# Operand parts stored part-first in device memory, and PE's step of attention A regrouped, in a one-core transformer kernel

## What was changed

All four tensors of parts get the part as their first dimension, in place of the head. A store of one part of one job then goes to 128 consecutive rows of 4 KB, where it went to 8 groups of 16 rows. Loads take the same rows in another stride. In attention A, the order of work in a step is changed on PE, ACT and DVE: PE now has position group 3, content scores low, two turns; content scores high, position group 0 and the tail; two turns; then combine, values and position groups 1 and 2. ACT copies position group 0 between its second and third exponential; DVE copies its position group before its first score half, and the tail between the two halves. The number and the shapes of the instructions on PE, ACT, DVE and POOL stay the same.

```diff
--- before.py
+++ after.py
@@ -54,6 +54,7 @@
 R_BANK = [2, 0, 1, 2]
 T_BANK = [0, 1, 0, 1]
 R_ACT = [0, 1, 2]
+R_MID = 0
 R_DVE = 3
 R_FIRST = 3
 HB = 4
@@ -110,10 +111,10 @@
 
 
 
-        qu_d = nc.dram_tensor("qu_parts", (H, PARTS * HD, S), BF16).ap()
-        qv_d = nc.dram_tensor("qv_parts", (H, PARTS * HD, S), BF16).ap()
-        k_d = nc.dram_tensor("k_parts", (H, PARTS * HD, S), BF16).ap()
-        pos_d = nc.dram_tensor("pos_parts", (H, PARTS * HD, S), BF16).ap()
+        qu_d = nc.dram_tensor("qu_parts", (PARTS, H, HD, S), BF16).ap()
+        qv_d = nc.dram_tensor("qv_parts", (PARTS, H, HD, S), BF16).ap()
+        k_d = nc.dram_tensor("k_parts", (PARTS, H, HD, S), BF16).ap()
+        pos_d = nc.dram_tensor("pos_parts", (PARTS, H, HD, S), BF16).ap()
         v_d = nc.dram_tensor("v_heads", (H, P, NT * VW), F32).ap()
         rel_d = nc.dram_tensor("rel_rows", (NB, FLAT), F32).ap()
 
@@ -420,9 +421,9 @@
                     sp_values(e, b, kind)
                 e.wait_ge(pj_low, jb * NC + (j + 1) * NC)
                 settle(e)
-                hs = dst[m * (H // KT):(m + 1) * (H // KT), :, :].rearrange("h (a d) s -> a h d s", a=PARTS)
+                hs = dst[:, m * (H // KT):(m + 1) * (H // KT), :, :].rearrange("a h d s -> a (h d) s")
                 for i in range(PARTS):
-                    e.dma_start(hs[i], parts[j % SETS][i]).then_inc(pj_stored[j % SETS], 16)
+                    e.dma_start(hs[i, :, 0:S], parts[j % SETS][i]).then_inc(pj_stored[j % SETS], 16)
             if kind == "A":
                 e.wait_ge(pj_stored[1], pj_count(b, kind, 1))
                 settle(e)
@@ -661,6 +662,12 @@
 
                 r, c, t, v = s + R_LEAD, s + C_LEAD, s + T_LEAD, s + V_LEAD
                 began = s >= 0
+                if here(r):
+                    if began or r >= 1:
+                        e.wait_ge(r_copied[0], base.tiles + r)
+                    rows_of(p, base, r, 3)
+                if here(c):
+                    content(p, base, c, 0, not began and c == 0)
                 if here(t):
                     e.wait_ge(AA["sub_lo"], base.tiles + (t + 1))
                     if here(r - 1):
@@ -668,43 +675,38 @@
                     else:
                         e.wait_ge(p_ready[2], base.tiles + t)
                     turn(t, 0)
-                if here(c):
-                    content(p, base, c, 0, not began and c == 0)
-                if here(t):
                     if here(r - 1):
                         e.wait_ge(r_copied[2], base.tiles + r)
                     else:
                         e.wait_ge(p_ready[3], base.tiles + t)
                     turn(t, 1)
+                if here(c):
+                    content(p, base, c, 1, not began and c == 0)
                 if here(r):
-                    if began or r >= 1:
-                        e.wait_ge(r_copied[0], base.tiles + r)
-                    rows_of(p, base, r, 3)
+                    e.wait_ge(r_copied[3], base.tiles + (r + 1))
+                    rows_of(p, base, r, 0)
+                    if here(v - 1):
+                        e.wait_ge(AA["po_copied"], base.tiles + v)
+                    row_tail(base, r, not began and r == 0)
                 if here(t):
                     e.wait_ge(AA["sub_hi"], base.tiles + (t + 1))
                     e.wait_ge(p_ready[0], base.tiles + (t + 1))
                     turn(t, 2)
-                if here(c):
-                    content(p, base, c, 1, not began and c == 0)
-                if here(t):
                     e.wait_ge(p_ready[1], base.tiles + (t + 1))
                     turn(t, 3)
-                if here(r):
-                    e.wait_ge(r_copied[3], base.tiles + (r + 1))
-                    rows_of(p, base, r, 0)
                 if here(s):
-                    e.wait_ge(tail_copied, base.tiles + (r if here(r - 1) else G))
+                    e.wait_ge(tail_copied, base.tiles + (r + 1 if here(r) else G))
                     combine(p, base, s)
+                if here(v):
+                    if not here(s):
+                        e.wait_ge(tail_copied, base.tiles + (r + 1))
+                    values(p, base, v)
                 if here(r):
                     if here(t):
                         e.wait_ge(p_ready[2], base.tiles + (t + 1))
                     elif r >= 1:
                         e.wait_ge(r_copied[1], base.tiles + r)
                     rows_of(p, base, r, 1)
-                    row_tail(base, r, not began and r == 0)
-                if here(v):
-                    values(p, base, v)
-                if here(r):
                     if here(t):
                         e.wait_ge(p_ready[3], base.tiles + (t + 1))
                     elif r >= 1:
@@ -718,22 +720,35 @@
             def step(p, base, s, here):
 
                 r, t = s + R_LEAD, s + T_LEAD
+
+                def rows_out(c):
+                    e.wait_ge(r_full[c], base.tiles + (r + 1))
+                    e.activation(rel[:, r % RING, c * CH:(c + 1) * CH], rg[:, R_BANK[c], :],
+                                 ACT.Copy).then_inc(r_copied[c], 1)
+
+                def probabilities(q):
+                    e.wait_ge(t_full[q], base.tiles + (t + 1))
+                    e.activation(pT[:, t % 2, q * CH:(q + 1) * CH], rg[:, T_BANK[q], :], ACT.Exp,
+                                 scale=SCALE).then_inc(p_ready[q], 1)
+
                 if here(t):
                     if s >= 0:
 
                         e.wait_ge(AA["pv_done"], base.tiles + (t - 1))
-                    for q in range(4):
-                        e.wait_ge(t_full[q], base.tiles + (t + 1))
-                        e.activation(pT[:, t % 2, q * CH:(q + 1) * CH], rg[:, T_BANK[q], :], ACT.Exp,
-                                     scale=SCALE).then_inc(p_ready[q], 1)
+                    probabilities(0)
+                    probabilities(1)
                 if here(r):
                     if s >= 0 or r >= RING:
 
                         e.wait_ge(rel_out[r % RING], moved(base, r - RING))
+                    rows_out(R_MID)
+                if here(t):
+                    probabilities(2)
+                    probabilities(3)
+                if here(r):
                     for c in R_ACT:
-                        e.wait_ge(r_full[c], base.tiles + (r + 1))
-                        e.activation(rel[:, r % RING, c * CH:(c + 1) * CH], rg[:, R_BANK[c], :],
-                                     ACT.Copy).then_inc(r_copied[c], 1)
+                        if c != R_MID:
+                            rows_out(c)
 
             in_order(e, b, step)
 
@@ -779,8 +794,6 @@
 
                 r, c, v = s + R_LEAD, s + C_LEAD, s + V_LEAD
                 first = s < 0 and c < 2
-                if here(c):
-                    score(p, base, c, 0, first)
                 if here(r):
                     if s >= 0 or r >= RING:
 
@@ -788,15 +801,17 @@
                     e.wait_ge(r_full[R_DVE], base.tiles + (r + 1))
                     e.tensor_copy(rel[:, r % RING, R_DVE * CH:(R_DVE + 1) * CH],
                                   rg[:, R_BANK[R_DVE], :]).then_inc(r_copied[R_DVE], 1)
+                if here(c):
+                    score(p, base, c, 0, first)
+                if here(r):
+                    e.wait_ge(tail_full, base.tiles + (r + 1))
+                    e.tensor_copy(rel[:, r % RING, S:W], tail).then_inc(tail_copied, 1)
                 if here(c):
                     score(p, base, c, 1, first)
                     largest(base, c, first)
                 if here(v):
                     e.wait_ge(AA["pv_done"], base.tiles + (v + 1))
                     e.tensor_copy(po_sb[:, v % OB, :], po).then_inc(AA["po_copied"], 1)
-                if here(r):
-                    e.wait_ge(tail_full, base.tiles + (r + 1))
-                    e.tensor_copy(rel[:, r % RING, S:W], tail).then_inc(tail_copied, 1)
                 if here(s) and s % OB == OB - 1:
                     normalise(p, base, s)
 
@@ -824,14 +839,14 @@
         def load_still(e, q, q_src, h, i, done):
 
             first, last, reps = GROUP[i]
-            e.dma_start(q[first:last:2, :], q_src[bass.ds(h, 1), 0:reps * HD, :]
-                        .rearrange("a (r d) s -> (a d) r s", d=HD)).then_inc(done, 16)
+            e.dma_start(q[first:last:2, :], q_src[0:reps, bass.ds(h, 1), :, 0:S]
+                        .rearrange("r a d s -> (a d) r s")).then_inc(done, 16)
 
         def load_moving(e, k, k_src, h, i, done):
 
             first, last, reps = GROUP[i]
-            e.dma_start(k[first:last:2, :], k_src[bass.ds(h, 1), i * HD:(i + 1) * HD, :]
-                        .rearrange("a (r d) s -> (a d) r s", d=HD).to_broadcast([HD, reps, S])).then_inc(done, 16)
+            e.dma_start(k[first:last:2, :], k_src[i:i + 1, bass.ds(h, 1), :, 0:S]
+                        .rearrange("r a d s -> (a d) r s").to_broadcast([HD, reps, S])).then_inc(done, 16)
 
         def load_pair(e, q, k, q_src, k_src, h, groups, done):
 
```

## The computation

```python
def attn_a(x, Wq, bq, Wk, bk, Wv, bv, Wp, bp, Wo, bo, u, v):
    q, k, val = heads(x @ Wq + bq), heads(x @ Wk + bk), heads(x @ Wv + bv)
    pos = (_sinusoid_pos_emb(S, D) @ Wp + bp).reshape(S, H, P).transpose(1, 0, 2)
    content_score = einsum('bhsp,bhtp->bhst', q + u, k)
    pos_score = _relative_shift(einsum('bhsp,htp->bhst', q + v, pos))
    weights = softmax((content_score + pos_score) / sqrt(P), axis=-1)
    out = einsum('bhst,bhtp->bhsp', weights, val)
    return out.transpose(0, 2, 1, 3).reshape(B, S, D) @ Wo + bo

x = x + attn_a(layernorm(x), ...)
x = x + ffn(layernorm(x), W1, b1, W2, b2)     # relu(h @ W1 + b1) @ W2 + b2
x = x + attn_b(layernorm(x), ...)             # 2048 tokens, causal, no relative part
x = x + ffn(layernorm(x), W1, b1, W2, b2)
```

## Baseline

| | |
|---|---|
| median of three runs | 10139.81 us |
| profiled execution, its own time | 10126.49 us |
| its span | 10124.7 us |
| mean granted TensorE clock | 0.954 |
| PE / DVE / ACT / POOL busy | 8878.6 / 5925.2 / 5848.2 / 2788.2 us |
| moved by DMA | 2552.01 MB, 252 GB/s over the span |
| `rel_rows<-rel` and `z<-rel_rows` | 1024 transfers each of 1088.0 and 1024.0 KB |

### Profiler output for the unedited kernel

How to read it: one execution, slowest core, us unless ns; L and a number is a source line. 1 busy time by engine, 2 the same in 40 slices (tenths; PEclk the granted TensorE clock), 3 DMA queues, 4 the chain that set the end, 5 groups by cost and what they waited for, 6 DMA issues and landing times. The chain is left out here.

```text
span 10124.7 us, 255387 instructions
## 1 busy us (share of the span) xinstructions
PE 8878.6 (88%) x91488; PEld 5861.3 (58%) x91488; DVE 5925.2 (59%) x12530; ACT 5848.2 (58%) x10811; POOL 2788.2 (28%) x2894
## 2 busy tenths in 40 slices
PE   5888889799788888989978888898997888889899
PEld 3666666445466666644546666664554666666345
DVE  4666664564466666457446666645745666663673
ACT  4766774454476676445447666644545666763454
POOL 2333332100233333210033333321003333332101
PEclk8999999899899999989989999998998999999899
DMA  7999993210699999321079999922107999992210
GB/s 271 404 393 392 406 407 154 67 35 25 259 403 389 388 404 398 142 68 35 24 280 405 394 394 401 395 114 71 32 25 307 402 388 392 406 398 93 66 36 23
DMA packets 439117, 2552.01 MB, mean 252 GB/s; under 512 B 59008, under 2 KB 89216, under 8 KB 175360
## 3 DMA queue, kind: packets, MB, share of 16 engines
q1 hardware_dynamic: 437760, 2534.40, 63.9%
HBM read 1284.53 MB, written 1248.85 MB: 250 GB/s over the span
## 5 line engine op out<-in xcount | busy, mean ns | idle before, releaser
L815 POOL TENSOR_SCALAR z<-z,nmax 128x1024 f32<-128x1024 f32 x2048 | 2277.9, 1123 | 3718.2 <-DVE nmax L764 3718.2
L754 DVE CUSTOM_DVE_ANT_0 z<-sc,z 128x1024 f32<-128x1024 f32 x2048 | 2497.4, 1220 | 1370.1 <-DMA z<-rel_rows 1038.5
L727 ACT ACTIVATE pT<-rg 128x512 f32<-128x512 f32 x4096 | 2449.0, 598 | 715.7 <-PE rg L635 656.1
L635 PE MATMUL rg<-ident,z 128*128 128x128 f32 x16384 | 2523.4, 277 | 58.6 <-issue 51.5
L635 PEld LDWEIGHTS rg<-ident,z 128*128 128x128 f32 x16384 | 1976.5, 142 | 742.3 <-ACT rel L735 296.6
L735 ACT ACTIVATE rel<-rg 128x512 f32<-128x512 f32 x3072 | 1721.9, 596 | 1157.5 <-PE rg L602 638.7
L1065 ACT ACTIVATE pT<-rg 128x512 f32<-128x512 f32 (+3 forms) x2560 | 1226.2, 530 | 830.2 <-PE rg L997 499.9
L602 PE MATMUL rg<-pos_s,qv_s 96*128 96x512 bf16 (+3 forms) x2560 | 908.1, 361 | 614.5 <-DVE rel L789 610.7
L1081 DVE TENSOR_REDUCE mx_b<-sc 128x1 f32<-128x1024 f32 (+7 forms) x1024 | 1004.2, 991 | 527.0 <-PE sc L979 290.0
L656 PE MATMUL op<-pT,xnT 128*32 128x128 f32 x32768 | 1130.2, 279 | 0.0
L656 PEld LDWEIGHTS op<-pT,xnT 128*32 128x32 f32 x32768 | 847.7, 111 | 247.5 <-issue 154.5
(11 more groups left out here) (115 smaller groups left out, 9099.0 us busy)
## 6 DMA issues: line engine op xcount, KB each, us to landing
rel_rows<-rel SPq DMA_DIRECT2D x1024, 1088.0 KB, 8.7
z<-rel_rows SPq DMA_DIRECT2D x1024, 1024.0 KB, 9.2
v_heads<-rel SPq DMA_DIRECT2D x8, 4096.0 KB, 12.6
xnT<-v_heads SPq DMA_DIRECT2D x128, 256.0 KB, 4.4
qu_parts<-z SPq DMA_DIRECT2D x36, 512.0 KB
pos_s<-pos_parts SPq DMA_DIRECT2D x64, 192.0 KB, 9.1
qv_parts<-z SPq DMA_DIRECT2D x24, 512.0 KB
k_parts<-z SPq DMA_DIRECT2D x24, 512.0 KB
```

The lines of the kernel that those rows point to most:

```text
L635: mm = e.transpose(rg[:, T_BANK[q], (j - 4 * q) * P:(j - 4 * q + 1) * P], z[:, n % RING, j * P:(j + 1) * P], ident[:, :])
L727: e.activation(pT[:, t % 2, q * CH:(q + 1) * CH], rg[:, T_BANK[q], :], ACT.Exp, scale=SCALE).then_inc(p_ready[q], 1)
L754: e.tensor_tensor_reduce(out=zs, in0=scf[:, 2 * half * CH:2 * (half + 1) * CH], in1=zs, scale=1.0, scalar=-3.0e38, op0=ALU.add, op1=ALU.ma ...
L815: e.tensor_scalar(zs, zs, 1.0, nmax[:, n % 2:n % 2 + 1], ALU.mult, ALU.add).then_inc(AA[done], 1)
```

## Measured

The edit saved 1.6% of the run time.

The median fell from 10138.53 us to 9970.38 us. The ratio of the times is 0.9835, with a 95% interval of 0.9816 to 0.9855: 1.65% less time. The profiled execution has a span of 9950.4 us, against 10124.7 us before.

A forecast was written before the change was run, and what follows sets the result against it. The prediction took half-rate stores to hold up the projections and transfers to bound attention A. From 10138.53 us, 140 us off for stores and 15 us for attention A's order gave 9985 us, range 9900 to 10060.

The forecast's parts named there:

- The reading that found it: In the projection phases, stores at DMA share 0.51 use half of 16 engines; as 128 rows all 16, about 400 GB/s.
- That it lay on the path: At the ends of projections A and B, ACT waits 14.8 us for stores and PE idles 34.3 and 32.4 us.
- The sum of the stores: In the projections, faster stores save (8 + 11 + 14) x 4 = 132 us, plus some 8 us in position: 140 us.
- Attention A bound by transfers, 15 us for the new order: In attention A, at DMA share 1.01, regrouping PE, ACT and DVE can only smooth the pipeline: 15 us.
- The way it could have been slower: In attention A, PE's and ACT's chain 0.3 us longer over 1024 steps costs 300 us, giving 10300 us; chance 0.04.

## Afterwards

### Why the prediction was right, and where its sizes were off

**The main cause.** The stores of the operand parts now run at the rate of all 16 DMA engines, where they ran at half of it. The new layout of the parts in device memory alone, with attention A untouched, took 9983.6 us against 10125.01 us (ratio 0.9855, 0.984 to 0.987), and the position and the eight projection phases hold 139 us of that. The whole change measured 0.9835 (0.9816 to 0.9855).

**The reading that found it: right.** The prediction read a DMA share (the mean busy share of the 16 engines) of 0.51 at 187 to 208 GB/s in the stretches of stores, beside 1.01 at 403 GB/s in attention A, as half of the engines idle because the 8 groups of a store are dealt out one to an engine. This could have been scattered memory instead. A layout with the parts first but one unused 4 KB row after each head's 16 keeps the rows together and makes the store 8 groups again: share 0.51, 188 GB/s, and a ratio of 1.0002 (0.9993 to 1.0011) to the kernel before. It is the shape that counts. The semaphore records in the traces say it more directly than the share. Each of the 126 stores of parts leaves 9 completions in the kernel before and in the one with the gap, one just after its issue and 8 as it lands, and 16 in the changed kernel, all as it lands. That fits 8 engines against 16. The Trainium skill, on its page "DMA: Bandwidth & Descriptors", section "Why a DMA increments its semaphore by 16 and not by 1", says that a transfer is split over the largest number of engines, up to 16, that divides the size of the slowest dimension on both sides; by that rule 8 x 16 rows against 128 partitions give 8 engines and 128 rows give 16, and the shares of 0.51 and about 1.0 agree.

**That it lay on the path: right.** The prediction argued from waits: ACT 14.8 us for a set of buffers to be stored, then PE 34.3 us idle at the end of projection A and 32.4 us at the end of B. Afterwards the three were 8.3, 16.7 and 16.8 us. The two waits of PE fell by 17.6 and 15.6 us, and the phases A and B grew shorter by 17.8 and 14.8 us in the mean.

**The sum of the stores: right, term by term within 2 us.** It forecast 19 us for each projection A, 14 us for each B, 8 us for the position phase, 140 us together. The two traces give 71.2 / 4 = 17.8 us, 59.0 / 4 = 14.8 us, 8.2 us, and 138 us. Inside A the split was a little off: ACT's wait ended 14.8 - 8.3 = 6.5 us sooner and not 8. The prediction took 15 us for the 5.8 MB of values and parts ahead of that wait, its bytes at 390 GB/s; from the issue of the values to the last landing it was 23.2 us before and 16.7 us after. The k stores behind them landed another 11.6 us sooner, where 11 us were forecast.

**Attention A bound by transfers, 15 us for the new order: right, the size by luck.** With the order of PE, ACT and DVE alone changed the kernel took 10108.13 us against 10125.01 us, ratio 0.9984 (0.9975 to 0.9993), which is 17 us. The 15 us was a guess: the rates that the prediction set beside it, 403 and 416 GB/s, are 3% apart and give no such figure. The pair of profiles shows 34 us in these phases, but traces of the same order differ there by up to 24 us, so the timed run is the measure. That transfers are the limit shows when bytes go: with each read of rows cut from 2048 to 1536 columns and the engines' work the same, the ratio to the kernel before fell from 0.9855 to 0.9438 in the old order and from 0.9835 to 0.9255 in the new.

**The way it could have been slower: it did not happen, and the opposite is true.** The prediction feared that the new order would lengthen the chain of PE and ACT through the shared banks beyond the 5.6 us of a step. With the lighter read, so that the chain can be seen, PE's median step was 4.91 us in the new order and 5.21 us in the old, and the kernels took 9382.27 us and 9569.45 us. A chain shorter by 0.3 us over 1024 steps would be 307 us. 187 us came out: the mean steps, 5.12 and 5.31 us, are less than 0.2 us apart, as a third of the new order's steps still wait for their rows. With the full read it was 17 us. That is where the rest of this half of the change went: behind the DMA.

### What to carry to other kernels

A DMA share that sits at one half while the queue is full is a question about the shape of the transfer: look at its slowest dimension, and lay the destination out so that the whole store is one run of rows (here 128 in place of 8 groups of 16). Even a gap of one row per group loses that. Then look for who waits for the last of these stores, since only that turns a rate into time. A reordering of the engines in a stretch whose transfers already run at their full rate was worth 17 us here until bytes were taken away, and 187 us then; to learn what it is worth, take bytes away in both orders and compare.

### What the runs showed of the hardware that was not expected

A DMA share of 1 doesn't say that the transfers are the limit. With the lighter read (1536 of 2048 columns) and attention A's old order the share was 0.99, hardly less than the 1.00 of the same kernel with the new order. Yet in the old order DVE waited 123.6 us of 800 for PE and 14.2 us for the rows, in the new one 0.3 and 58.2 us, and the rate was 381 GB/s against 395. The packets, of nearly the same mean size (6.07 and 6.09 KB), took 252 ns in the mean against 247. The rate beside the share, and what the readers of the data wait for, tell the two cases apart.

The shape of a store also goes with what it costs to issue. SyncE's issues of one job's three stores, with nothing queued ahead of them, in the kernel before and then in the changed one (start, us, engine, line, tensors):

```profile
2591.94 4.06 SPq L425 DMA_DIRECT2D qu_parts<-z  x3
```

```profile
2554.05 1.68 SPq L426 DMA_DIRECT2D qu_parts<-z  x3
```

That is 1.35 us a store in the mean as 8 groups and 0.56 us as 128 rows, for the same 128 rows of 4 KB. One by one they took 0.72, 0.66 and 2.58 us against 0.37, 0.43 and 0.79 us. The kernel with one unused row after each head's 16 had 4.08 us for three, so here too it is the shape and not the place. Whether the long third issue waits for the slower transfers ahead of it isn't shown.
